# Sandwich block on one core: job numbers counted exactly, two G quarters moved into batch 0, prologue reordered

### What is the reference?

```python
# x: (8, 1024, 256) float32, one (8 batches) after the other
xn = layernorm(x)
q, k, v = xn @ Wq, xn @ Wk, xn @ Wv
scores = where(causal, q @ k.T, -max)          # per batch, 1024 x 1024
attn = softmax(scores * 256 ** -0.5)
x = x + layernorm((attn @ v) @ Wo)
idx = argmax(log_softmax(logits) - log(-log(u)))   # one of 8 FFN weights
x = x + layernorm(layernorm(x) @ W[idx] + b[idx])
```

### What does the change do?

The job numbers are now counted over the steps that exist, so the no-op steps on TensorE and VectorE (`before_first`) are gone. TensorE's wait for A1's bank before batch 0 moves to V0. G2 and G3 of batch 0 are no longer done in the prologue: they stand where the batch's list has them, G2 after S2 and G3 after S3. The choice's two small loads move from SyncE's queue to ScalarE's, and the choice comes first on ScalarE and VectorE; the centring of the FFN weights moves from the prologue to its end (U0) and into batch 0 (before E1 and M1), the later steps of these weights from M2, E2, S2 to M4, E4, S4 and from M4 to M6. A0 comes before X0, J0 (row sums of Wo) after X1, G1 before X2, and the dummy matmuls go from 22 + 13 + 25 + 6 to 22 + 13 + 14.

```diff
-    PE_BEFORE = "D22 W0 W1 D13 X0 A0 X1 D25 W2 G0 D6 X2 X3 G1 A1 G2 G3"
-    ACT_BEFORE = "W0 H0 J0 H1 X0 A0 X1 B0 H2 H3 G0 J1 X2 X3 G1 U0 A1 U1 G2 G3 E0"
-    DVE_BEFORE = "L0 L1 W1 B0 J0 L2 L3 X0 A0 X1 W2 B1 G0 X2 X3 U0 G1 A1 G2 G3"
+    PE_BEFORE = "D22 W0 W1 D13 A0 X0 X1 D14 W2 G0 G1 X2 X3 A1 G2 G3"
+    ACT_BEFORE = "B0 W0 H0 H1 A0 X0 X1 J0 H2 H3 G0 J1 G1 X2 X3 A1 G2 G3 E0 U0"
+    DVE_BEFORE = "B0 L0 L1 W1 B1 L2 L3 A0 X0 X1 W2 J0 G0 G1 X2 X3 A1 G2 G3"
...
+    def kept_of(text):
+
+        late = {(kind, n) for kind, n, ahead in PE_TURNS if kind == "G" and ahead == 0}
+        return [job for job in steps_of(text) if job not in late]
...
+    numbers = {}
+    for s in range(B):
+        for kind, n, g, ahead in jobs_of(PE_TURNS if s < B - 1 else PE_LAST_TURNS):
+            if begins(kind, n) <= s + ahead < B:
+                numbers[(kind, n, g, s + ahead)] = len(BEFORE_JOBS) + len(numbers)
...
-            sp.dma_start(logits[:, :], ffn_logits[None, :]).then_inc(choice_loaded, 16)
-            sp.dma_start(noise_u[:, :], ffn_u[None, :]).then_inc(choice_loaded, 16)
...
             act.dma_start(wq[:, :, :], Wq.rearrange("(k p) n -> p k n", p=PART)).then_inc(wq_loaded, 16)
 
+            act.dma_start(logits[:, :], ffn_logits[None, :]).then_inc(choice_loaded, 16)
+            act.dma_start(noise_u[:, :], ffn_u[None, :]).then_inc(choice_loaded, 16)
...
-                    if s == 0 and (kind, n) == ("E", 2):
+                    if s == 0 and (kind, n) == ("E", 1):
+                        ffn_weights(1)
+                    if s == 0 and (kind, n) == ("E", 4):
                         act.wait_ge(wf_fine, 1)
                         ffn_weights(2)
...
-                    if (kind in "RFYV" and b.known == -1) or (kind in "XG" and b.known == 0):
-                        before_first(kind.replace("R", "O"), n, b)
...
-                    if s == 0 and (kind, n) == ("M", 2):
+                    if s == 0 and (kind, n) == ("M", 1):
+                        negative_means(2, 5, 2)
+                    if s == 0 and (kind, n) == ("M", 4):
                         ffn_weights_centred()
-                    if s == 0 and (kind, n) == ("M", 4):
+                    if s == 0 and (kind, n) == ("M", 6):
                         ffn_weights_low()
...
-            wvo_job = Before("A", 1)
-            pe.wait_ge(bank_drained[wvo_job.bank], wvo_job.used + 1)
...
-                    if b.known == -1 or (kind in "XG" and b.known == 0):
-                        before_first(kind, n, b)
...
-                        if s == 0 and n == 2:
+                        if s == 0 and n == 4:
                             ffn_column_means()
...
-                        take_bank(job)
+                        take_bank(job, *([Before("A", 1)] if b.known == 0 and n == 0 else []))
```

More of the change, by code:

```diff
@@ L150, in sandwich_block_kernel, with begins @@
     PE_TURNS, PE_LAST_TURNS = turns_of(PE_ORDER), turns_of(PE_LAST)
[L151 to L157, removed]
+    def kept_of(text):
+        late = {(kind, n) for kind, n, ahead in PE_TURNS if kind == "G" and ahead == 0}
+        return [job for job in steps_of(text) if job not in late]
+    BEFORE_JOBS = [job for job in kept_of(PE_BEFORE) if job[0] in "XGA"]
+    BEFORE_SPLITS = [job for job in kept_of(ACT_BEFORE) if job[0] in "XGA"]
+    def begins(kind, n):
+        return 1 if kind in "LKHBXWD" or (kind, n) in BEFORE_JOBS else 0
+    numbers = {}
[3 more added lines that the diff above has]
+                numbers[(kind, n, g, s + ahead)] = len(BEFORE_JOBS) + len(numbers)
     class Job:
         def __init__(self, b, kind, n, g=0):
[L162 to L168, removed]
+            place = numbers[(kind, n, g, b.known)]
+            self.bank, self.used = place % NB, place // NB
     class Before:
@@ L173, in __init__ @@
             self.bank, self.used = place % NB, place // NB
-            self.offset = self.used
             self.splits = BEFORE_SPLITS.index((kind, n)) + 1
@@ L199, in sandwich_block_kernel, with g_job, g_count @@
     turned_by_pe = counts_of(in_act, "T")
+    def g_job(b, n):
+        return Before("G", n) if b.known == 0 and ("G", n) in BEFORE_JOBS else Job(b, "G", n)
+    def g_count(b, n):
+        return b.count(NP, n + 1) - sum(kind == "G" for kind, _n in BEFORE_JOBS)
     def t_count(b, n, g):
@@ L626, in ffn_weights @@
                     nc.scalar.activation(wf_hi[:, :, :], wf[:, :, :], ACT.Identity).then_inc(wf_hi_ready, 1)
-            for kind, n in steps_of(ACT_BEFORE):
+            for kind, n in kept_of(ACT_BEFORE):
                 if kind == "W":
@@ L673, in sequence @@
                     b = Batch(s, ahead)
-                    if s == 0 and (kind, n) == ("E", 2):
+                    if s == 0 and (kind, n) == ("E", 1):
+                        ffn_weights(1)
+                    if s == 0 and (kind, n) == ("E", 4):
                         act.wait_ge(wf_fine, 1)
                         ffn_weights(2)
-                    if not b.exists(kind in "HXG"):
+                    if not b.exists(begins(kind, n)):
                         continue
@@ L793, in negative_means @@
                                         ALU.mult).then_inc(neg_means_ready, 1)
-            for kind, n in steps_of(DVE_BEFORE):
+            for kind, n in kept_of(DVE_BEFORE):
                 if kind == "L":
@@ L834, in _ @@
                                     ALU.subtract).then_inc(v_ends_ready, 1)
[L836 to L841, removed]
             def ffn_weights_centred():
@@ L858, in sequence @@
                     b = Batch(s, ahead)
-                    if (kind in "RFYV" and b.known == -1) or (kind in "XG" and b.known == 0):
-                        before_first(kind.replace("R", "O"), n, b)
-                    if not b.exists(kind in "LKXG"):
+                    if not b.exists(begins(kind, n)):
                         continue
-                    if s == 0 and (kind, n) == ("M", 2):
+                    if s == 0 and (kind, n) == ("M", 1):
+                        negative_means(2, 5, 2)
+                    if s == 0 and (kind, n) == ("M", 4):
                         ffn_weights_centred()
-                    if s == 0 and (kind, n) == ("M", 4):
+                    if s == 0 and (kind, n) == ("M", 6):
                         ffn_weights_low()
@@ L906, in sequence @@
                     elif kind == "G":
-                        g_lo_quarter(Job(b, "G", n), n, g_hi_ready, b.count(NP, n + 1 - NP))
+                        g_lo_quarter(Job(b, "G", n), n, g_hi_ready, g_count(b, n))
                     elif kind == "L":
@@ L961, in take_bank @@
             def take_bank(job, *inputs):
-                if job.offset:
+                if job.used:
                     pe.wait_ge(bank_drained[job.bank], job.used)
@@ L1006, in _ @@
             pe.wait_ge(consts_ready, 1)
-            for kind, n in steps_of(PE_BEFORE):
+            for kind, n in kept_of(PE_BEFORE):
                 if kind == "D":
@@ L1037, in _ @@
                     last.then_inc(bank_full[job.bank], 1)
-            wvo_job = Before("A", 1)
-            pe.wait_ge(bank_drained[wvo_job.bank], wvo_job.used + 1)
-            def before_first(kind, n, b):
-                job = Job(b, kind, n)
-                take_bank(job)
-                pe.nop(nofuse=True).then_inc(bank_full[job.bank], 1)
             def ffn_column_means():
@@ L1058, in sequence @@
                     b = Batch(s, ahead)
-                    if b.known == -1 or (kind in "XG" and b.known == 0):
-                        before_first(kind, n, b)
-                    if not b.exists(kind in "XG"):
+                    if not b.exists(begins(kind, n)):
                         continue
@@ L1072, in sequence @@
                             m = 2 * (n // (NT // 2)) + 1
-                            g = Before("G", m) if b.known == 0 else Job(b, "G", m)
+                            g = g_job(b, m)
                             pe.wait_ge(bank_drained[g.bank], g.used + 1)
@@ L1143, in sequence @@
                     elif kind == "G":
-                        g_quarter(Job(b, "G", n), [] if n % 2 else [Job(b, "X", n), Job(b, "X", n + 1)], n)
+                        g_quarter(Job(b, "G", n), [] if n % 2 else [Before("X", q) if b.known == 0 else Job(b, "X", q) for q in (n, n + 1)], n)
                     elif kind == "X":
```

### What does the profiler show before the change?

The page is one execution under the profiler, slowest core; times in us unless marked ns, Lnnn a source line. Parts: engine busy times, 40 slices in busy tenths (PEclk is TensorE's granted clock), DMA queues, the critical chain, the costliest instruction groups (busy, mean ns, idle before and its releaser), DMA issues.

```text
span 408.2 us, 8083 instructions
## 1 busy us (share of the span) xinstructions
PE 395.2 (97%) x2844; PEld 374.2 (92%) x2844; DVE 310.4 (76%) x788; ACT 254.2 (62%) x635; POOL 186.1 (46%) x335
## 2 busy tenths in 40 slices
PE   7987999999999999999999999999999999999994
PEld 7777989999999999999999999999999999999993
DVE  4574968689695978869786896869786896667776
ACT  5876577646766577645776577655776467554633
POOL 5203265514583264723764264823755145522233
PEclk9998999999999999999999999999999999999999
DMA  6310581027701574025711466105820356000002
GB/s 206 90 55 2 166 218 54 27 97 220 175 29 50 164 210 119 26 87 176 203 54 41 133 201 161 35 27 179 236 76 28 99 192 150 0 27 26 2 27 103
DMA packets 29051, 42.59 MB, mean 104 GB/s; under 512 B 2260, under 2 KB 27220, under 8 KB 29012
## 3 DMA queue, kind: packets, MB, share of 16 engines
q1 hardware_dynamic: 28740, 41.82, 34.9%
q10 hardware_dynamic: 272, 0.26, 0.2%
HBM read 21.76 MB, written 20.32 MB: 103 GB/s over the span
## 4 chain that ended last, share of the span: by engine, by line
PE 90%; issue 6%; POOL 1%; POOLq 1%; ACT 1%; DVE 0%; DVEq 0%
PE bank L973 57%; PE score L973 23%; PE bank L1127 3%; PE bank L987 3%; PE bank L1098 2%; POOLq L510 1%; PE score L1081 1%; POOL f_rstd L496 0%; ACT xn L589 0%; POOLq L508 0%; POOL x_shift L511 0%; POOL mask L489 0%; ACT squares_junk L736 0%; DVE f_sb L940 0%; POOL x_nm L507 0%
## 5 line engine op out<-in xcount | busy, mean ns | idle before, releaser
L973 PE MATMUL bank<-v_hi,pT_lo 128*128 128x258 f32 x288 | 83.0, 288 | 0.2
L973 PE MATMUL bank<-v_hi,pT_hi 128*128 128x258 f32 x288 | 81.0, 281 | 0.0
L973 PE MATMUL bank<-v_lo,pT_hi 128*128 128x258 f32 x288 | 81.0, 281 | 0.0
L496 POOL TENSOR_TENSOR o_rstd<-o_ss,minus_half 128x1 f32<-128x1 f32 x64 | 35.5, 555 | 96.4 <-ACT squares_junk L729 96.4
L973 PE MATMUL score<-xT_hi,g_lo 128*128 128x384 f32 (+4 forms) x176 | 63.6, 361 | 0.1
L877 DVE CUSTOM_DVE_ANT_0 neg_scores<-score,mask 128x128 f32<-128x128 f32 (+3 forms) x64 | 47.8, 747 | 19.7 <-PE score L1081 11.4
L973 PE MATMUL score<-xT_hi,g_hi 128*128 128x384 f32 (+4 forms) x176 | 61.7, 351 | 0.0
L973 PE MATMUL score<-xT_lo,g_hi 128*128 128x384 f32 (+4 forms) x176 | 61.6, 350 | 0.0
L539 POOL TENSOR_TENSOR pT_lo<-p_turn,pT_hi 128x640 fp32r<-128x640 f32 (+3 forms) x28 | 55.1, 1990 | 13.1 <-ACT pT_hi L701 13.1
L973 PEld LDWEIGHTS bank<-v_hi,pT_lo 128*128 128x128 f32 x288 | 54.3, 188 | 1.2 <-DVE f_sb L940 0.4
L973 PEld LDWEIGHTS bank<-v_lo,pT_hi 128*128 128x128 f32 x288 | 54.5, 189 | 0.6
(11 more groups left out here) (111 smaller groups left out, 1074.6 us busy)
## 6 DMA issues: line engine op xcount, KB each, us to landing
x_sb<-in_L_attn_x_dram SPq DMA_DIRECT2D x32, 256.0 KB, 3.0
out_dram<-f_sb SPq DMA_DIRECT2D x31, 256.0 KB, 2.2
p_kept<-p_turn SPq DMA_DIRECT2D x7, 960.0 KB, 4.3
p_turn<-p_kept SPq DMA_DIRECT2D x28, 240.0 KB, 4.4
p_kept<-p_turn SPq DMA_DIRECT2D x7, 704.0 KB, 3.1
p_turn<-p_kept SPq DMA_DIRECT2D x28, 176.0 KB, 3.9
p_turn<-in_L_attn_Wq_dram ACTq DMA_DIRECT2D x1, 256.0 KB, 3.6
p_turn<-in_L_attn_Wk_dram SPq DMA_DIRECT2D x1, 256.0 KB, 3.8
```

What stands on the lines that cost most here:

```text
L496: return nc.gpsimd.tensor_tensor(dst[:, n0:n1], ve[:, n0:n1], minus_half[:, n0:n1], ALU.pow)
L973: last = nc.tensor.matmul(dst, l, r, start=(i == 0), stop=(i == len(passes) - 1))
```

### How fast was the old version?

| what | before |
|---|---|
| median time of 3 runs | 410.1 us |
| profiled execution, its own time | 410.2 us |
| its span | 408.2 us |
| PE busy | 395.2 us (97%) |
| DVE busy | 310.4 us (76%) |
| ACT busy | 254.2 us (62%) |
| POOL busy | 186.1 us (46%) |
| share of PE in the chain that ended last | 90% |

### What happened to the run time?

Run time went down by 1.0%.

The changed kernel took 406.08 us (median of 4 runs, 405.94 to 406.26) beside 410.24 us for the kernel before: a ratio of 0.9899, 95% interval 0.9882 to 0.9916. One of the four executions of the kernel before took 2219.13 us and is in that median; without it the median is 410.10 us. The profiled executions have spans of 408.2 and 404.2 us.

What follows compares the result with a forecast made beforehand. TensorE, busy 97% of the span, was taken as the bound, with only its idle and slow time in the first 40 us to win: 0.93 + 2.65 + 1.8 = 5.4, less 1.2, gives 4.2 us off; 405.8 us, range 403.0 to 408.6.

Steps and rivals of the forecast that it cites:

- The gap of 2.65 us ahead of V0 and the no-op: TensorE idles 2.65 us ahead of V0, where a VectorE no-op must first pass a queue; all 2.65 us counted recoverable.
- The gap of 0.93 us ahead of S0: TensorE idles 0.93 us ahead of S0 until A1's low half is there; all 0.93 us counted recoverable.
- The clock: After the second gap the clock falls; S5's 12 products start 0.32 us apart instead of 0.17, 1.8 us recoverable.
- The new wait of 1.2 us: At S4, for G3's low half, late because VectorE and ScalarE first do the FFN centring; some 1.2 us lost.
- The choice at the head of ScalarE's list: In the prologue on ScalarE, it may delay the first transposes somewhat; 1 to 2 us in the strongest opposing case.
- its worst case: Choice delays ScalarE 1 to 2 us, S4's wait equals the old gap, the clock falls again, nothing won: 411.5 us.
- the sum of 5.4 - 1.2 us: First 40 us: 0.93 + 2.65 + 1.8 = 5.4 us recoverable, less 1.2 us new wait: 4.2 us off.
- the gap that G2 and G3 would fill: TensorE's gap ahead of V0, where G2 and G3, about 2.7 us by estimate, would lie; S0 starts that much sooner.

Runs made afterwards that it cites:

- the first four experiments: Kernel before with exact job numbers alone, 407.94 us, or gap filled, 408.80 us; changed kernel with G2 and G3 back in prologue, 408.48 us, or no-ops back, 406.09 us.
- the last two: Kernel before with only G2 and G3 of batch 0 moved, 411.72 us; changed kernel with the choice put back behind X1, 407.56 us.

### Why was the prediction right, and where its reasons were not?

The forecast was 405.8 us, 403.0 to 408.6; measured were 406.08 us. The direction, the size and the place (the first part of batch 0) were right. The reasons were right in part.

**Main cause.** Moving two products (G2 and G3 of the first batch) out of the prologue, together with a prologue in which A1 no longer stands behind the FFN weights, lets S0, the first scores of batch 0, start 4.25 us sooner (18.63 instead of 22.88 us). The two products (1.39 us each) are 2.78 us of that, the wait of 0.93 us ahead of S0 is gone, and 0.54 us come from the rest of the prologue, whose steps were not tested one by one. ScalarE's normalisation of the next batch (H0) needs row statistics that stand in VectorE's list behind the first scores, and starts 2.72 us sooner (28.54 instead of 31.26 us). The other 1.53 us are spent between S0 and H0, which were 8.38 us apart and now are 9.91: G2 stands there now, and the centring of the FFN weights (with the two products back in the prologue it is 8.98 us, 0.60 more than before).

From H0 to the product O4 the changed kernel takes 23.15 us, on a chain of ScalarE, VectorE and GpSimd, and behind O4 all is as before (352.4 and 352.5 us to the end). The stretch from H0 to O4 was 24.52 us before, 24.52 - 23.15 = 1.37 us more, because TensorE, which was the chain there from V0 on, lost its clock: with the gap ahead of V0 filled by dummy matmuls and V0 still late it was 22.97 us. 2.72 + 1.37 = 4.09 us is the shift of O4. Neither half of the move does it alone: with the two products back in the prologue the changed kernel took 408.48 us; with only these two products moved in the kernel before it took 411.72 us, and in the profiled execution S0 waited 5.00 us for A1, which stood behind the FFN weights' load.

**What bounds the kernel: right for the kernel before, not for the kernel after.** The prediction looked for the gain in the idle and slow time of TensorE in the first 40 us, since TensorE is busy for 97% and makes up most of the chain that ended last. Before the change TensorE was indeed that chain from V0 (33.12 us) to O4. After it, how much of the gain reached the end was settled by ScalarE, VectorE and GpSimd until 51.69 us: TensorE was 38.31 - 33.22 = 5.09 us ahead at V1 and only 4.09 us ahead at O4, where it now waits 1.45 us for GpSimd.

**The gap of 2.65 us ahead of V0 and the no-op: seen rightly, weighted wrongly.** The gap went away, and the no-op did hold V0: in all four profiled kernels that have it V0 starts 1.86 us behind H0, and with the exact job numbers alone V0 started at 29.86 instead of 33.12 us. But the kernel then took 407.94 us, and with all no-ops put back into the changed kernel it took 406.09 us, although V0 started 0.97 us later than without them. Adding the gap to the gain as 2.65 us was the step that failed. Without the fallen clock, V0's wait was worth 22.97 - 22.17 = 0.80 us between H0 and O4 in the kernel before (the kernel with the dummy matmuls against the one with the exact job numbers alone) and nothing in the changed kernel; the rest was slack against the other engines.

**The gap of 0.93 us ahead of S0: right.** It went away, and it was no slack, since H0 follows S0: in the run with the exact numbers alone S0 happened to start 0.38 us sooner, and H0 started 0.36 us sooner.

**The clock: right mechanism, size nearly right.** The prediction took 1.8 us for S5, as if all its 12 products ran at the slow step of 0.32 us. The clock came back after nine of them: S5 took 3.41 us before (34.90 to 38.31) and 2.21 us after (31.01 to 33.22), 1.20 us. With the gap filled by dummy matmuls the kernel took 408.80 instead of 410.05 us, 1.25 us, and the stretch from H0 to O4 1.55 us less.

**The new wait of 1.2 us: the cause partly right, the place wrong.** It was expected at S4, for G3's low half, because ScalarE and VectorE now do the FFN weights' centring first. S4 started at 27.54 us right behind the matmuls for the FFN weights' column means, which the change had put there (from 26.46 us) and which covered that time. The later steps of these weights cost elsewhere: two that the change moved to later places are in the chain from H0 to O4 (0.53 us on ScalarE, 0.59 us on VectorE), and this stretch is 23.15 us with them there and 22.17 us in the kernel before with the exact job numbers alone, where they are not in the chain. That these 0.98 us are theirs, and the 0.60 us ahead of H0 the centring's, is read from the chains and lists; no run moves these steps alone. That the loss has nearly the forecast size is chance.

**The choice at the head of ScalarE's list: a visible wait, but well placed.** The prediction feared that it delays the first transposes, and in its worst case takes the whole gain. It costs 1.44 us of idle TensorE ahead of A0, but with the choice put back behind X1 the kernel took 407.56 us: the same work of ScalarE then delays A1 and S0, which started 1.52 us later.

So the sum of 5.4 - 1.2 us hit the result in part by luck, with one term that was mostly slack (the 2.65 us ahead of V0), one a little too large (the clock) and one misplaced (the new wait). The prediction counted S0's sooner start only through the gap that G2 and G3 would fill, and did not follow what it does to ScalarE, where 2.72 of the 4.09 us arose.

### What carries over to other kernels?

An engine that is 97% busy can be off the chain for 20 us, and a change can move the chain away from it: before adding up its gaps, follow what the product behind them needs from other engines (here O4, GpSimd's pass and ScalarE's list) and ask when that chain starts. Take work that nothing needs yet out of a prologue, but move with it what the remaining prologue waits for, here a load that stood in front of a needed step in an in-order list; half of such a move can gain nothing. A visible new wait is not a loss in itself: the same work put elsewhere can cost more.

### What did the runs show of the hardware?

**A no-op on VectorE signals before earlier VectorE work is done.** V0's bank was released by a no-op that stands in VectorE's list behind the low half of T2. With the no-ops put back into the changed kernel, ScalarE's high halves of T1 and T2 (the second is the one that T2's low half waits for), and VectorE's low half of T2 (timelines of ScalarE and of VectorE):

```profile
29.52 0.74 ACT L590 ACTIVATE pT_hi<-bank 128x256 fp32r<-128x256 f32 x2
```

```profile
31.59 0.55 DVE L779 TENSOR_TENSOR pT_lo<-bank,pT_hi 128x384 fp32r<-128x384 f32 x1
```

The second high half ended at 29.52 + 0.74 = 30.26 us and V0 started at 30.38; the subtraction began only at 31.59 us. In the kernel before it is the same: the high half ended at 33.00 us, V0 started at 33.12, the subtraction at 34.34. So in both kernels V0 started 0.12 us after the last wait ahead of the no-op was met, while VectorE still had earlier work to do; that is why V0 started 0.97 us later than in the changed kernel and not the 2.9 us that were expected. The Trainium skill, "VectorE: DVE Perf Modes", section "Two Vector instructions with no wait between them", counts a no-op among the instructions that the sequencer handles alone; the 1.2 us by which V0 started ahead of the subtraction agree with that.

**The clock falls in some executions only.** Of the 25 executions of the kernel before that were timed beside the first four experiments, the 9 with a mean granted clock of 0.996 or more took 408.18 to 409.47 us, the 16 at 0.994 or less 409.84 to 413.75 us. Of the 19 beside the last two, 7 had 0.996 or more (six took 408.10 to 408.49 us, one 410.02) and 12 had 0.994 or less (409.49 to 413.05 us). All 4 of the changed kernel had 0.997 or 0.998. The median of the 9 is 408.77 us, as that of the kernel with the gap filled (408.80): so the part of the gain that the clock gives is there only in executions in which it falls, and beside the others the changed kernel is about 2.7 us faster. Where the clock fell is seen in the profiled executions alone; for the others it is inferred from the mean.

In the profiled execution of the kernel before, the clock fell after 2.65 us without a matmul, and not at once: from its second product on V0's products start 0.12 us apart, as in the changed kernel, and the steps are longer only from 34.30 us on, 1.2 us after matmuls had begun again. The slow products of S5 start 0.32 us apart instead of 0.17, so they ran at the lower of the two levels, 1.2 instead of 2.4 GHz. A gap of 1.98 us ahead of O0 in the profiled run with the exact numbers alone was followed by a window at 1.00, but 4 of the 10 executions of that kernel had a mean clock of 0.992 or less and took 409.19 to 409.58 us, beside 407.47 to 408.05 for the others. The Trainium skill, "TensorE: Matmul & The Clock Gate", section "HAM oscillation — how this bites in real kernels", says that waits between matmuls can throttle TensorE again; the rows of the kernel before agree that they can.
